# A transformer block with routed experts on one core: the router's 28 steps divided between a batch's tail and the next batch's attention

### What does this kernel compute?

```python
h = _layernorm(x) * (1 + ca) + sa
x = x + ga * attention(h)                      # causal softmax, 16 heads
h = _layernorm(x) * (1 + cb) + sb
scores = sigmoid(h @ router_weight.T)          # 16 experts
s_choice = scores + router_bias
...                                            # the best two of four groups of experts
_, topk_idx = lax.top_k(masked, TOP_K)         # four experts for each token
w = take_along_axis(scores, topk_idx, axis=1)
w = w / (w.sum(-1, keepdims=True) + 1e-20) * ROUTED_SCALE
y_e = silu(h @ w_gate[e].T) * (h @ w_up[e].T) @ w_down[e].T
x = x + gb * sum_e(combine[:, e:e + 1] * y_e)
```

### What does the change do?

Steps 0 to 15 of the router stay in the tail, and 0 to 13 now run in one piece. Steps 16 to 27 run in pairs 0 to 2 of the next batch, at four places in each pair, and with them the ranking on TensorE, the placing of the tokens and the table of tiles; the scatters run later (heads 6 to 13), the gathers earlier (heads 0 to 5) and into four buffers. One mask matmul of 384 columns takes the place of one of 256 and one of 128; for this two blocks of keys are swapped in the score fill. A group's slots begin in the tail of the next group's first batch. Of the third group ten slots are taken out of the last batches and run after the last tail, during the last routing; the pads of the last group stand between the fifth and the sixth of them on the sync queue. One more batch is left over for the last phase (batches 7 to 15 instead of 8 to 15).

```diff
+ROUTER_PARTS = (((16,), (17,), (18,), (19,)),
+                ((20,), (21, 22), (23, 24), (25,)),
+                ((26,), (27,), (), ()))
...
-TAIL_PLACES = (4, 1)
-MORE_PLACES = (7, 3)
-BEGIN_PAIR = 4
-END_PAIR = 3
-SECOND_IN_PAIR = (7, 6)
+TAIL_PLACES = (4, 7)
+MORE_PLACES = (1, 3, 5, 6)
+BEGIN_PLACE = 4
+END_PAIR = 6
+RANK_PAIR = 1
+TABLE_PAIR = 3
+YG_BUFS = 4
+KEPT = 10
+GATHERS = {0: (0, 1, 2), 1: (3, 4, 5), 2: (6, 7, 8), 3: (9, 10, 11), 4: (12, 13), 5: (14, 15)}
+SCATTERS = {h: (2 * h - 12, 2 * h - 11) for h in range(6, 14)}
...
     for b in range(PART_FIRST[2], BATCH):
-        if PART_OF[pending[0]] <= PART_OF[b] - 2:
+        behind = PART_OF[b] - PART_OF[pending[0]]
+        if behind >= 3 or behind == 2 and b > PART_FIRST[PART_OF[b]]:
             combines[b] = pending.pop(0)
...
             store_x1(LAST)
-            fill_pads(len(PARTS) - 1)
+            for i in range(KEPT):
+                if i == KEPT // 2:
+                    fill_pads(len(PARTS) - 1)
+                slot(FIRST_DUO[-1] - KEPT + i)
+            store_rows(FIRST_DUO[-1] - 1)
             part_begin(len(PARTS) - 1)
...
-                        mm(s_bank[:, at:at + n], QT[s_rows, p, qt * P:(qt + 1) * P], KT[s_rows, p, 0:n],
+                        keys = KT[s_rows, p, 0:n]
+                        if qt == 1:
+                            keys = keys.rearrange("p (b n) -> p b n", b=2)[:, ::-1, :]
+                        mm(s_bank[:, at:at + n], QT[s_rows, p, qt * P:(qt + 1) * P], keys,
                            start=True, stop=False, skip_group_check=True)
...
-                    for lo, hi, n in (((3 * P, SEQ, P),), ((0, 2 * P, 2 * P), (3 * P, SEQ, P)), ((2 * P, 3 * P, P),))[k % 3]:
+                    for lo, hi, n in (((3 * P, SEQ, P),), ((0, 3 * P, 3 * P),), ((2 * P, 3 * P, P),))[k % 3]:
...
-                        if b:
-                            pe.wait_ge(placed.sem, placed.at(b - 1, 1))
+                    if g == 0 and b:
+                        pe.wait_ge(router.sem, router.at(b - 1, 26))
...
                     step(h1, 0)
+                    if p == RANK_PAIR and b:
+                        rank(b - 1)
...
             for b in range(BATCH):
                 attention(b)
                 tail(b)
+            for i in range(KEPT):
+                if i == 2:
+                    rank(LAST)
+                slot_a(FIRST_DUO[-1] - KEPT + i)
+                slot_b(FIRST_DUO[-1] - KEPT + i)
+            part_end(len(PARTS) - 2)
...
                     if ahead:
                         row_max(b, p + 2, 0)
                     if p + 1 < PAIRS:
                         maxima_in(b, p + 1)
+                    router_part(0)
                     if ahead:
                         row_max(b, p + 2, 1)
                         row_max(b, p + 2, 2)
                     if slots:
                         gate(slots[0])
+                    router_part(1)
                     if ahead:
                         row_max(b, p + 2, 3)
                     if slots:
                         up(slots[0])
+                    router_part(2)
                     if ahead:
                         row_max(b, p + 2, 4)
                         row_max(b, p + 2, 5)
                         maxima(b, p + 2)
...
+                    router_part(3)
+                    if p == 2 and b:
+                        place_tokens(b - 1)
+                    if first and p in (2, 3):
+                        tile_table(PART_OF[b - 1], p - 2)
...
-                route(b, 0, 1, 2)
+                route(b, *range(14))
                 units(10)
-                route(b, 3, 4, 5, 6, 7, 8, 9, 10)
                 units(11)
-                route(b, 11, 12, 13)
                 units(12)
-                route(b, 14, 15)
                 if more:
                     row_max(n, 0, 0)
-                route(b, 16)
                 units(13)
-                route(b, 17, 18)
                 if more:
                     row_max(n, 0, 1)
+                route(b, 14)
+                if more:
+                    row_max(n, 0, 2)
+                route(b, 15)
+                if more:
+                    row_max(n, 0, 3)
                 units(14)
-                route(b, 19, 20, 21)
-                if more:
-                    row_max(n, 0, 2)
-                    row_max(n, 0, 3)
                 units(15)
-                route(b, 22, 23, 24)
...
-                place_tokens(b)
...
+            route(LAST, 16, 17, 18)
+            kept(0, 1)
+            route(LAST, *range(19, 25))
+            kept(2)
+            route(LAST, 25, 26, 27)
+            place_tokens(LAST)
+            kept(3)
+            tile_table(len(PARTS) - 1, 0)
+            tile_table(len(PARTS) - 1, 1)
+            kept(*range(4, KEPT))
```

More of the change, by code:

```diff
@@ L80, in plan @@
         first, end, last = PART_FIRST[k], PART_FIRST[k] + PARTS[k], k + 1 == len(PARTS)
-        pairs = [(b, p) for b in range(first, end) for p in range(PAIRS) if b > first or p > BEGIN_PAIR]
+        pairs = [(b, p) for b in range(first + 1, end) for p in range(PAIRS)]
         if not last:
@@ L84, in plan @@
         wanted = [(b, p, 0) for b, p in pairs]
-        wanted += [(b, PAIRS, u) for u in TAIL_PLACES for b in range(first, end)]
-        wanted += [(b, PAIRS, u) for u in MORE_PLACES for b in range(first, end)]
-        wanted += [(b, p, 1) for p in SECOND_IN_PAIR for b in range(first, end)]
+        for u in TAIL_PLACES + MORE_PLACES:
+            wanted += [(b, PAIRS, u) for b in range(first, end) if b > first or u >= BEGIN_PLACE]
         q = FIRST_DUO[k - 1]
-        for b, p, u in sorted(wanted[:DUOS[k - 1]]):
+        for b, p, u in sorted(wanted[:DUOS[k - 1] - (KEPT if last else 0)]):
             if p == PAIRS:
@@ L368, in gathers_done @@
         def gathers_done(eng, batches):
-            for i in range(2):
-                eng.wait_ge(gathered[i].sem, gathered[i].at(batches * TILES // 2, 0))
+            for i in range(YG_BUFS):
+                eng.wait_ge(gathered[i].sem, gathered[i].at(batches * TILES // YG_BUFS, 0))
         def left_tile(s):
@@ L492, in batch @@
                 for p in range(PAIRS):
[L493 to L500, removed]
+                    if b in COMBINE and p == 6:
+                        load_residual(COMBINE[b], 0)
+                        load_residual(COMBINE[b], 1)
                     for q in PAIR_SLOTS.get((b, p), []):
                         slot(q)
-                    if b in COMBINE and p >= 6:
-                        store_out(COMBINE[b], p - 6)
-                        load_residual(COMBINE[b], p - 4)
+                    if first and p == 5:
+                        fill_pads(k - 1)
+                    if first and k >= 2 and p == END_PAIR:
+                        store_rows(FIRST_DUO[k - 1] - 1)
                 for u in range(TAIL_SLOTS):
+                    if first and u == BEGIN_PLACE:
+                        part_begin(k - 1)
                     if (b, u) in TAIL_SLOT:
                         slot(TAIL_SLOT[b, u])
[L509 to L512, removed]
+                    if b in COMBINE and u in (0, 1):
+                        store_out(COMBINE[b], u)
+                        load_residual(COMBINE[b], 2 + u)
+                    if b in COMBINE and u in (4, 6):
+                        store_out(COMBINE[b], u // 2)
             for b in range(BATCH):
@@ L752, in attention @@
                         slot_b(slots[1])
-                    if p == 0 and b and PART_OF[b] != PART_OF[b - 1]:
+                    if p == TABLE_PAIR and b and PART_OF[b] != PART_OF[b - 1]:
+                        pe.wait_ge(ot_ready.sem, ot_ready.at(b, 1))
                         table_rows(PART_OF[b - 1])
@@ L874, in tail @@
                     qkv(n, 3)
+                if b and PART_OF[b] != PART_OF[b - 1]:
+                    part_begin(PART_OF[b - 1])
                 tail_unit(8)
@@ L893, in tail @@
                     fill_s(n, 0, 0)
-                tail_unit(13)
-                if more:
-                    fill_s(n, 0, 1)
-                tail_unit(14)
-                if more:
[L899 to L903, removed]
+                for i in range(4):
+                    if more:
+                        fill_s(n, 0, 1 + i)
+                    if late is not None:
+                        slot_piece(late, i)
+                if more:
                     fill_s(n, 0, 5)
-                rank(b)
-                if more:
                     fill_s(n, 1, 0)
@@ L1181, in _ @@
             ac.wait_ge(consts_in.sem, 176)
-            copy(mask_h[:], mask[:])
+            copy(mask_h[:, 0:2 * P], mask[:])
+            copy(mask_h[:, 2 * P:3 * P], mask[:, 0:P])
             copy(idn_h[:], idn[:]).then_inc(setup_a.sem, 1)
@@ L1199, in _ @@
                 tail(b)
+            for q in range(FIRST_DUO[-1] - KEPT, FIRST_DUO[-1]):
+                slot_a(q)
+                slot_b(q)
+            part_end(len(PARTS) - 2)
```

(51 more changed lines are left out.)

57 lines of the change are left out of this document (20 added, 37 removed).

### Where does the old version spend its time?

The page is one execution under the profiler, slowest core; times in us unless marked ns, Lnnn a source line. Parts: engine busy times, 40 slices in busy tenths (PEclk is TensorE's granted clock), DMA queues, the critical chain, the costliest instruction groups (busy, mean ns, idle before and its releaser), DMA issues. The chain is left out here.

```text
span 2491.3 us, 37895 instructions
## 1 busy us (share of the span) xinstructions
PE 2095.4 (84%) x11408; PEld 1314.0 (53%) x11408; DVE 1443.7 (58%) x3602; ACT 996.8 (40%) x2036; POOL 887.1 (36%) x1242
## 2 busy tenths in 40 slices
PE   6988888888899999988898999988998989648840
PEld 4454545454656555555555565554656565436520
DVE  3555556566564646466666656576666666524445
ACT  2333343423445444434344454444454544314420
POOL 1114141414141313225253443535262534343346
PEclk8676767677989898978999898989899999869975
DMA  5010101112131213124233223334232424256655
GB/s 188 1 39 30 39 31 38 38 33 79 42 113 50 95 43 98 56 68 129 77 117 98 93 72 113 91 98 123 79 115 73 130 64 130 72 161 196 189 154 142
DMA packets 172241, 223.89 MB, mean 90 GB/s; under 512 B 21872, under 2 KB 151552, under 8 KB 170512
## 3 DMA queue, kind: packets, MB, share of 16 engines
q1 hardware_dynamic: 147472, 154.33, 19.8%
q0 software_dynamic: 24576, 67.14, 8.7%
HBM read 129.03 MB, written 100.75 MB: 92 GB/s over the span
## 5 line engine op out<-in xcount | busy, mean ns | idle before, releaser
L974 ACT ACTIVATE probs<-ps_t 128x512 f32<-128x512 f32 (+1 forms) x768 | 399.2, 526 | 657.7 <-PE ps_t L577 650.1
L583 PE MATMUL ps_s<-KT,QT 64*128 64x256 f32 (+2 forms) x1024 | 450.1, 483 | 39.9 <-DVE mmax L1219 17.1
L577 PE MATMUL ps_t<-QT,KT 64*128 64x256 f32 (+2 forms) x1024 | 404.3, 444 | 58.6 <-DVE mmax L1219 45.6
L1219 DVE TENSOR_REDUCE mmax<-ps_s 128x1 f32<-128x512 f32 (+1 forms) x512 | 316.4, 620 | 223.3 <-PE ps_s L587 209.4
L1775 POOL DMA_INDIRECT sorted_x<-h_tok,place_u x256 | 253.8, 991 | 362.3 <-DVE place_u L1522 297.8
L635 PE MATMUL ps_m<-w_exp,hT 128*128 x1280 | 354.0, 410 | 12.4 <-issue 10.2
L1752 POOL TENSOR_SCALAR_AFFINE_SELECT probs<-probs 128x384 f32<-128x384 f32 x256 | 135.3, 529 | 546.9 <-ACT probs L974 546.2
L1791 POOL DMA_INDIRECT yg<-sorted_y,row_y x256 | 250.8, 980 | 200.8 <-DVE xc L1281 105.9
L577 PEld LDWEIGHTS ps_t<-QT,KT 64*128 64x128 f32 x1024 | 190.5, 210 | 247.6 <-issue 196.3
L635 PEld LDWEIGHTS ps_m<-w_exp,hT 128*128 128x128 f32 x1280 | 231.2, 200 | 67.5 <-issue 43.9
L583 PEld LDWEIGHTS ps_s<-KT,QT 64*128 64x128 f32 x1024 | 209.3, 227 | 81.7 <-DVE mmax L1219 35.6
(11 more groups left out here) (175 smaller groups left out, 2981.5 us busy)
## 6 DMA issues: line engine op xcount, KB each, us to landing
xs<-sorted_x SPq DMA_DIRECT2D x320, 128.0 KB
sorted_y<-ye SPq DMA_DIRECT2D x160, 256.0 KB
x_in<-x SPq DMA_DIRECT2D x16, 512.0 KB, 4.4
x<-x SPq DMA_DIRECT2D x16, 512.0 KB, 3.9
x_dram<-x SPq DMA_DIRECT2D x16, 512.0 KB, 5.3
sorted_x<-zeros SPq DMA_DIRECT2D x64, 128.0 KB
xc<-x_dram SPq DMA_DIRECT2D x64, 128.0 KB
y<-xc SPq DMA_DIRECT2D x64, 128.0 KB, 2.6
```

What stands on the lines that cost most here:

```text
L577: t_last = mm(t_bank[:, at:at + SEQ - q0], KT[t_rows, t_pair, kt * P:(kt + 1) * P], QT[t_rows, t_pair, q0:SEQ], start=True, stop=True)
L583: mm(s_bank[:, at:at + n], QT[s_rows, p, qt * P:(qt + 1) * P], KT[s_rows, p, 0:n], start=True, stop=False, skip_group_check=True)
L974: nc.scalar.activation(probs[:, h % PROB_BUFS, at:at + n], ps_t[:, f % 2, 0:n], ACT.Exp, scale=SCALE)\
L1219: ins = nc.vector.tensor_reduce(mmax[:, h, qt:qt + 1], ps_s[:, f % 2, 0:(qt + 1) * P], AX_X, ALU.max)
```

### How fast was the old version?

| | |
|---|---|
| Time, median of 3 runs | 2489.47 us (2486.24 to 2494.16) |
| The profiled execution | 2493.37 us, its span 2491.3 us |
| TensorE busy | 2095.4 us (84% of the span) |
| VectorE busy | 1443.7 us (58%) |
| ScalarE busy | 996.8 us (40%) |
| GpSimd busy | 887.1 us (36%) |
| Mean granted TensorE clock | 0.852 |
| Router begins (the exponential of its logits), batch 0 | 166.8 us |
| batches 1, 2, 3 (no slots so far) | within 286 to 292, 410 to 420, 530 to 540 us |
| batches 4, 9 | within 670 to 680, 1350 to 1360 us |
| batch 15, the last | 2171.1 us |
| TensorE's longest wait in the kernel, at the first transposes of the last group | 28.1 us |

### Faster or slower?

The edit saved 0.74% of the run time.

| | before | changed |
|---|---|---|
| Time, median of 16 runs each | 2493.32 us (2484.39 to 2497.14) | 2470.35 us (2461.84 to 2493.32) |
| Ratio to before, 95% interval | | 0.9926 (0.9904 to 0.9948) |
| Span of the profiled execution | 2491.3 us | 2466.4 us |
| Last router's start | 2171.1 us | 2120.7 us |
| From the last router's start to the last group's first transposes | 43.5 us | 76.2 us |

The changed kernel is 23 us faster by the medians. By the two traces the last router starts 50 us earlier, the last routing takes 33 of these back, and what follows gives 7.

A forecast was written before the change was run, and what follows sets the result against it. TensorE was taken to set the pace, except at batch ends, where VectorE's router steps and row maxima hold it up. 2489 us less 50 (router steps) and 15 (mask) gave 2424 us, expected between 2375 and 2468.

The forecast's parts named there:

- the division: Batch ends: router steps 16 to 27 leave fifteen tails, 76 us of VectorE time; a third charged, about 50 us gained.
- its strongest rival: Pairs 0 to 2: steps delay row maxima, TensorE's clock falls there, pads delay last group 21 us; 2510 us, slower 0.11.
- The mask: Score fills: joining drops 256 of 1024 mask matmuls, at most 70 us; columns stay, so a fifth, 15 us gained.
- The held-back slots: Last routing: ten slots fill TensorE's hole, saving batches about 14 us; pads delay the last group about as much; zero.

### Why was the prediction right and wrong?

It said faster, and the kernel is faster: 0.9926 of the time before (0.9904 to 0.9948). It said 65 us, and 23 us came. That the direction came out is in part luck: of the two gains that it added up, the larger one is not there, and the smaller one came by a way that it had left out.

**The main cause of the 23 us is the joined mask, one matmul of 384 columns in place of one of 256 and one of 128, and not the division of the router's steps.** With the two matmuls put back and the rest of the change kept, the kernel took 2499.3 us, 1.0022 of before (0.9989 to 1.0055): no gain is left. The joined mask alone in the kernel before took 2479.0 us, 12 us less than before on the same chip. With the router's steps put back into the tail the kernel took 2471.0 us, as fast as with all of the change. So about half of the gain is the mask's by itself, and the other half comes only with the mask and something else of the change together; no run shows what.

**As far as the runs show, it acts through TensorE's clock.** The changed kernel spends 665 us a run at 1.2 GHz, the one before 747 us, 82 us more; with two mask matmuls put back it is 723 us, with the router's steps put back 667 us. In the profiled runs, with 667 and 741 us, all of the difference lies in the fifteen tails, with 172 and 250 us. From run to run of one and the same kernel the time follows this number at 0.37 us for each us (16 runs before, correlation 0.92; 16 runs changed, 0.95); 13 runs of the kernel before on another chip, which lie within 20 us of each other at 1.2 GHz, don't show it (0.22). At 0.37 the 82 us are worth 30 us, an estimate. Read off the two lines at 700 us, which no run of the kernel before reached, the changed kernel takes 2485 us and the one before 2477 us, so it has some 8 us more to do; what is left is near the measured 23 us. No run changed the clock alone, so this share is argued and not shown. The Trainium skill (TensorE: Matmul & The Clock Gate, "Terms") puts the price of throttled time at half of it where the clock is halved, which would be 41 us, an estimate by its rule; the runs gave less, and the measurement decides.

**The step that failed: the division.** The prediction counted 76 us of VectorE time out of fifteen tails, 5.1 us each, charged a third for the pairs they went to, and kept 50 us. Measured with the steps put back: nothing. It took VectorE's time for TensorE's. From a router's start to the next attention TensorE was idle for 3.8 us a batch in the kernel before, 54 us in all fifteen, less than the 76 us; in the changed kernel 2.5 of the 3.8 us are still there. The tails did get shorter, 61.3 to 55.8 us in the mean of eight ordinary batches (with slots, and not the first of a group), but their part at 1.2 GHz fell from 15.1 to 6.3 us, which at 0.37 us for each us is 3.3 of the 5.5 us (an estimate). Against the rest, pairs 0 to 2 grew from 27.1 to 28.6 us. The same shows in two kernels without a 2.0 us wait of TensorE in pair 5, of which the next paragraph tells: the divided one took 2420.9 us and the one with the steps in the tail 2426.7 us, which their intervals don't tell apart. Divided, pairs 0 to 2 take 28.6 us against 26.5 us. The tails take 58.8 and 58.9 us, but the divided one has 14.1 us at 1.2 GHz against 8.4 us, so at equal clock it would be some 2 us shorter (the same estimate), just what the pairs cost. The prediction had named such an end as its strongest rival, with TensorE waiting in pairs 0 to 2 and the clock falling there. Nothing was gained, as this rival said, but its clock didn't come: these pairs have 3.5 us at 1.2 GHz against 2.7 us before.

**The mask: a size that came near, for a wrong reason.** The prediction took a fifth of 70 us as the price of 256 matmuls, 15 us. At full clock a score fill takes 659 ns with one mask matmul and 662 ns with two, under 1 us for all 256 fills. The 12 us of the mask alone came with the clock, which the prediction said it would not count. In pair 5 of a batch TensorE waits 2.0 us for a row maximum, while VectorE takes the next batch's norm statistics. Before, the clock fell behind this wait in seven of eight ordinary batches and pairs 5 to 7 took 29.2 us; with the joined mask alone it fell in one, and they took 26.0 us. That makes 26 us in the eight batches, of which other stretches took about half back. The wait is needed for this fall: with the statistics spread over pairs 2 to 5 the wait and the fall are both gone, the kernel before took 2461.9 us (31 us less, with two masks and no other part of the change), and the changed one 2420.9 us (49.5 us less). These gains are not the clock's alone. Pairs 5 to 7 fell to 23.9 us, 2.1 us below those with the mask alone, and this is the wait itself; its longest gaps add up to 27 us in the kernel before and 30 us in the changed one.

**The held-back slots: zero, as predicted, by luck.** The first transposes of the last group come 76.2 us after the last router's start instead of 43.5 us, 33 us more where the prediction had 14; the pads held the sync queue for 20.24 us and TensorE waited 19.27 us for rows behind them. But putting the ten slots back cost batches 12 to 15 17.5 us and the last group 22 us, and the kernel took 2474.7 us, 0.9932 of before (0.9909 to 0.9955): no difference. The two wrong sizes cancelled.

**What stays open.** Why the mask acts on the clock. With the columns and the order of keys kept, three matmuls took 2487.0 us and lost most of the gain, so splitting the matmul matters; but three were not worse than two. Nor does the number rule the fall in pair 5: with one mask matmul in the kernel before it came in one of eight batches, with one in the changed kernel in seven, with three there in four. A pattern that small shifts disturb by chance fits all of this and was not tested further. Nor does one place in the traces hold the 29 us that the changed kernel loses without the joined mask. That kernel's time at 1.2 GHz is 58 us longer (723 against 665 us), which at 0.37 is 21 us of the 29 us, an estimate; its ordinary batches are 1.3 us longer, and the rest is spread over the others.

### What carries over to other kernels?

Before counting an engine's moved work as time saved, count how long the engine that sets the pace is idle there: 3.8 us a batch here, for 5.1 us of VectorE's steps, and 2.5 us of it stayed. Look for TensorE's short waits: taking one of 2.0 us a batch out gained 31 and 49.5 us, the wait itself and the clock behind it together, more than any part of the change did. When a small edit moves the time by ten times its own price, compare the granted clock of equal stretches before explaining it by the instruction, and compare several batches, since the fall can come in one and stay away in the next.

### What did the runs show of the hardware that was not expected?

The same 2.0 us wait of TensorE, in the same place of the same program but for its mask matmuls, was followed by the lower clock in seven of eight batches in one kernel and in one of eight in the other; in the changed kernel it was seven of eight with the joined mask and four of eight with three mask matmuls. One kernel's runs lie as far apart as 2461.8 and 2493.3 us with nothing changed, at mean clocks of 0.868 and 0.857. Two kernels with the same instructions up to the last routing, the changed one and the one with spread pads, took 122.3 and 125.7 us for batch 1.
